# Cross attention's first scores multiplied inside the projection's last steps, late query copies set back

**Profiler page.** One profiled execution on the slowest core, in us unless ns is written; L12 is line 12 of the kernel. 1 busy time (PEld: TensorE's weight loads), 2 busy tenths in 40 slices (PEclk: granted clock), 3 DMA queues, 4 the chain that ended last, 5 costly groups with the idle time before them and its releaser, 6 DMA issues. The chain is left out here.

```text
span 740.0 us, 15806 instructions
## 1 busy us (share of the span) xinstructions
PE 672.8 (91%) x5509; PEld 452.3 (61%) x5514; DVE 584.0 (79%) x1142; ACT 421.1 (57%) x1324; POOL 384.4 (52%) x340
## 2 busy tenths in 40 slices
PE   8997899997666799999997999799999999999987
PEld 5674677786334454444445776476777777776754
DVE  4667899766889766676767898988888898889787
ACT  2667878655668312222348785365656565665675
POOL 1502755292345244333695553566666778777412
PEclk9999999999989799999999999999999999999999
DMA  8564000200000233410000000023422212121001
GB/s 242 157 191 179 1 2 2 81 21 1 1 2 0 74 98 107 178 36 1 22 23 1 2 2 1 22 65 102 134 90 61 64 46 66 45 65 24 1 8 51
DMA packets 33606, 41.96 MB, mean 57 GB/s; under 512 B 15104, under 2 KB 23296, under 8 KB 32640
## 3 DMA queue, kind: packets, MB, share of 16 engines
q1 hardware_dynamic: 32304, 39.95, 18.0%
q10 hardware_dynamic: 1232, 1.11, 0.5%
HBM read 40.00 MB, written 1.05 MB: 55 GB/s over the span
## 5 line engine op out<-in xcount | busy, mean ns | idle before, releaser
L2414 POOL TENSOR_TENSOR ra_direct<-ra_direct,ra_crossed 128x512 f32<-128x512 f32 x64 | 81.2, 1269 | 71.0 <-DVE ra_crossed L2600 70.7
L2600 DVE SCALAR_TENSOR_TENSOR ra_crossed<-bank,ra_bias,ra_sin 64x512 f32<-64x512 f32 x128 | 96.0, 750 | 1.9
L1816 POOL TENSOR_TENSOR r_turned<-r_times_a,r_times_b 128x1024 f32<-128x1024 f32 x24 | 56.4, 2350 | 65.0 <-DVE r_times_b L2038 65.0
L799 POOL TENSOR_TENSOR c_probs<-c_probs,c_inverse 128x512 f32<-128x512 f32 x32 | 33.2, 1039 | 59.6 <-DVE c_inverse L826 59.6
L2549 ACT ACTIVATE ra_probs_t<-bank 64x256 f32<-64x256 f32 x64 | 24.2, 378 | 61.2 <-PE bank L2488 60.8
L2557 ACT ACTIVATE ra_probs<-ra_masked,ra_neg_max 128x64 f32<-128x64 f32 x128 | 43.0, 336 | 18.3 <-DVE ra_neg_max L2620 17.9
L763 ACT ACTIVATE c_probs<-bank,c_neg_max 128x128 f32<-128x128 f32 x128 | 45.5, 382 | 13.1 <-DVE c_neg_max L817 13.1
L2124 POOL TENSOR_TENSOR ra_w_lo<-ra_raw,ra_w_hi 128x768 f16<-128x768 f32 x32 | 52.7, 1646 | 0.0
L58 PE MATMUL bank<-xt_hi,ra_w_hi 128*128 128x512 f16 x128 | 49.3, 385 | 0.9 <-PEq L1760 0.9
L58 PE MATMUL bank<-xt_lo,ra_w_hi 128*128 128x512 f16 x128 | 49.0, 383 | 0.0
L58 PE MATMUL bank<-xt_hi,ra_w_lo 128*128 128x512 f16 x128 | 49.0, 383 | 0.0
(11 more groups left out here) (311 smaller groups left out, 2211.9 us busy)
## 6 DMA issues: line engine op xcount, KB each, us to landing
ra_raw<-l_attn_w_dram SPq DMA_DIRECT2D x32, 384.0 KB, 3.1
wq<-l_wq_dram SPq DMA_DIRECT2D x16, 256.0 KB, 3.2
wo<-l_wo_dram SPq DMA_DIRECT2D x16, 256.0 KB, 3.9
wkcq<-l_wkcq_dram SPq DMA_DIRECT2D x16, 192.0 KB, 3.4
ra_wo<-l_attn_wo_dram SPq DMA_DIRECT2D x1, 2048.0 KB, 10.8
wqr<-l_wqr_dram SPq DMA_DIRECT2D x16, 96.0 KB, 3.2
x_res<-x_dram ACTq DMA_DIRECT2D x4, 256.0 KB, 4.8
wkv<-l_wkv_dram SPq DMA_DIRECT2D x16, 64.0 KB, 2.9
```

What stands on the lines that cost most here:

```text
L799: nc.gpsimd.tensor_tensor(out=probs[u][:, at, :], in0=probs[u][:, at, :], in1=inverse[u][:, at].unsqueeze(2).broadcast_to([P, HP, L]), op= ...
L1816: nc.gpsimd.tensor_tensor(out=turned[k % 3][:], in0=times_a[k % 2][:], in1=times_b[k % 2][:], op=ALU.add).then_inc(rotated, 1)
L2414: nc.gpsimd.tensor_tensor(out=direct[e][k][:], in0=direct[e][k][:], in1=crossed[k][:], op=ALU.add).then_inc(roped, 1)
L2600: ins = nc.vector.scalar_tensor_tensor(dst[out_lo:out_lo + rows].rearrange("p t (b s) -> p (t b) s", b=2), src[lo:lo + rows], bias[e][lo:l ...
```

**Timings so far.**

- time, median of 3 runs: 746.51 us (743.38 to 746.92)
- profiled execution: time, span: 741.63 us, 740.0 us
- TensorE busy: 672.8 us (91%)
- VectorE busy: 584.0 us (79%)
- ScalarE busy: 421.1 us (57%)
- GpSimd busy: 384.4 us (52%)
- mean granted TensorE clock: 0.979

**Computes.**

```python
q_hk = (hidden_q @ Wq.T).reshape(b, s, H, K)
q_big = jnp.einsum('bshk,hkq->bshq', q_hk, w_kc_q)
kv_rope = kv_c * cos[None] + _rotate_half(kv_c) * sin[None]
q_r = jnp.einsum('bshq,hqr->bhsr', q_big, W_qr)
k_r = jnp.einsum('bld,hdr->bhlr', kv_rope, W_kr)
scores = jnp.einsum('bhsr,bhlr->bhsl', q_r, k_r)
attn = jax.nn.softmax(scores, axis=-1)
ctx_c = jnp.einsum('bhsl,bld->bhsd', attn, kv_rope)
ctx_lat = jnp.einsum('bhsd,hkd->bshk', ctx_c, w_kc_kv)
out = ctx_lat.reshape(b, s, H * K) @ Wo.T
```

**Change tried.** In step n = 6 of the projection, after the last pair's weights are folded, TensorE multiplies batch 0's scores of heads 0 to 7 and then projects the last pair's first half, which goes to bank 2; the second halves of pairs 6 and 7 go to banks 4 and 5. The order of the four last projections becomes (6,0), (7,0), (6,1), (7,1), and `place` counts them so. VectorE takes the last pair's folded weights ahead of the copy of (6,0), the maxima of batch 0's heads 0 to 7 ahead of the copy of (7,0), and sets the low copies of (6,1) and (7,1) behind the first and second batch of cross attention. ScalarE runs the first exponentials ahead of the copy of (6,1), and copies (7,1) behind batch 1's exponentials. Batch 1's maxima on VectorE stand ahead of batch 0's second reciprocal, and TensorE gets three multiplications of 512 columns behind batch 1's scores whose result isn't used (`busy`). Layer 1's cross attention uses the same functions with its order unchanged.

```diff
--- before.py
+++ after.py
@@ -237,7 +237,17 @@
         step(n, n % 2, n // 2, n + 1 < PAIRS)
 
 
-def latent_query_steps(nc, g, tag, done, first_bank, products=1):
+def place(n, half):
+
+    early, late = (PAIRS - 1, 0), (PAIRS - 2, 1)
+    if (n, half) == early:
+        return 2 * (PAIRS - 2) + 1
+    if (n, half) == late:
+        return 2 * (PAIRS - 2) + 2
+    return 2 * n + half
+
+
+def latent_query_steps(nc, g, tag, done, query_bank):
 
 
     m = g.m
@@ -245,15 +255,15 @@
     HD = P // 2
 
     def high(act, n, u, half):
-        act.wait_ge(done, products * (2 * n + half + 1))
-        src = g.bank[first_bank + half][:].rearrange("p (b s) -> p b s", b=BH)
+        act.wait_ge(done, place(n, half) + 1)
+        src = query_bank(n, half)[:].rearrange("p (b s) -> p b s", b=BH)
         for e in range(2):
             nc.scalar.activation(m.q_stack[0:HD, half * BH:(half + 1) * BH, 2 * n + e, :],
                                  src[e * HD:(e + 1) * HD], ACT.Copy).then_inc(hi_done, 1)
 
     def low(dve, n, u, half):
-        dve.wait_ge(hi_done, 2 * (2 * n + half) + 2)
-        src = g.bank[first_bank + half][:].rearrange("p (b s) -> p b s", b=BH)
+        dve.wait_ge(hi_done, 2 * place(n, half) + 2)
+        src = query_bank(n, half)[:].rearrange("p (b s) -> p b s", b=BH)
         for e in range(2):
             at = (slice(half * BH, (half + 1) * BH), 2 * n + e)
             nc.vector.tensor_tensor(m.q_stack[HD:P, at[0], at[1], :], src[e * HD:(e + 1) * HD],
@@ -381,7 +391,12 @@
         m_done, m_hi, m_lo = g.sem("p0_m_done"), g.sem("p0_m_hi"), g.sem("p0_m_lo")
         o_done, o_high, o_kept = g.sem("p0_o_done"), g.sem("p0_o_high"), g.sem("p0_o_kept")
         q_done = g.sem("p0_q_done")
-        lat = latent_query_steps(nc, g, "p0", q_done, 4)
+        LAST_BANKS = {(PAIRS - 1, 0): 2, (PAIRS - 2, 1): 4, (PAIRS - 1, 1): 5}
+
+        def query_bank(n, half):
+            return g.bank[LAST_BANKS.get((n, half), 4 + half)]
+
+        lat = latent_query_steps(nc, g, "p0", q_done, query_bank)
         bank_a = g.bank[0][0:Q2, 0:4 * DC].rearrange("p (h c d) -> p h c d", h=2, c=2)
         bank_b = g.bank[1][:, 0:2 * DC].rearrange("p (h d) -> p h d", h=2)
         bank_m = g.bank[2][:, 0:CC * P].rearrange("p (c n) -> p c n", c=CC)
@@ -396,7 +411,7 @@
         room = {"ctx_lo": [left[:, v * PAIRS * P:(v + 1) * PAIRS * P].rearrange("p (n b s) -> p n b s", n=PAIRS, b=2)
                            for v in range(2)]}
         att = cross_attention_steps(nc, g, own, "c0", ((0, 1), (6, 7), (2, 3), 4, 5),
-                                    (lat.lo_done, 4 * PAIRS - 2, 4 * PAIRS), room, weights)
+                                    (lat.lo_done, 4 * PAIRS - 4, 4 * PAIRS), room, weights)
         x_loaded, ident_loaded = [g.sem(f"x_loaded{q}") for q in range(2)], g.sem("ident_loaded")
         block = own.enter_context(nc.Block())
 
@@ -484,18 +499,24 @@
                 if isinstance(n, int) and n == 0:
                     pe.wait_ge(ln.ready, (half + 1) * ln.ready_count // 2)
                 pe.wait_ge(m_lo, n + 1)
-                wait(pe, lat.lo_done, 2 * (2 * n + half - 1))
+                if (n, half) == (PAIRS - 2, 1):
+                    pe.wait_ge(lat.lo_done, 2 * place(PAIRS - 2, 0) + 2)
+                elif n < PAIRS - 1:
+                    wait(pe, lat.lo_done, 2 * (2 * n + half - 1))
+                elif half:
+                    pe.wait_ge(lat.lo_done, 2 * place(PAIRS - 3, 1) + 2)
                 factors = []
                 for c in range(CC):
                     xs = [x[:, c, half * TH:(half + 1) * TH, :] for x in (m.xt_hi, m.xt_lo)]
                     factors += split_factors(fold_hi[u][:, c, :], fold_lo[u][:, c, :], *xs)
-                accumulate(nc, g.bank[4 + half][:], factors).then_inc(q_done, 1)
+                accumulate(nc, query_bank(n, half)[:], factors).then_inc(q_done, 1)
 
             def step(n, u, i, more):
                 v = 1 - u
                 if more:
                     multiply_b(n + 1, v)
-                project(n, u, 0)
+                if more:
+                    project(n, u, 0)
                 if isinstance(n, int) and n == 0:
                     for k in (2, 3):
                         ln.transpose(pe, k)
@@ -504,6 +525,9 @@
                     multiply_o(n + 1, v)
                 if later(n):
                     multiply_a(n + 2, u, i + 2)
+                if n == PAIRS - 2:
+                    att.score(pe, 0, (0,))
+                    project(PAIRS - 1, v, 0)
                 project(n, u, 1)
                 if n in KEY_GROUPS:
                     keys.tensor(pe, KEY_GROUPS[n])
@@ -521,7 +545,8 @@
                 ln.transpose(pe, k)
             multiply_a(1, 1, 1)
             pair_loop(step)
-            att.tensor(pe)
+            att.score(pe, 0, (1,))
+            att.tensor(pe, 1)
 
         @block.scalar
         def _(act):
@@ -548,7 +573,7 @@
                 v = 1 - u
                 if more:
                     keep_b(n + 1)
-                lat.high(act, n, u, 0)
+                    lat.high(act, n, u, 0)
                 if isinstance(n, int) and n == 0:
                     for k in (2, 3):
                         ln.high(act, k)
@@ -557,7 +582,11 @@
                     keep_o(n + 1)
                 if later(n):
                     keep_a(n + 2)
-                lat.high(act, n, u, 1)
+                if n == PAIRS - 2:
+                    lat.high(act, PAIRS - 1, v, 0)
+                    att.exponentials(act, 0, 0)
+                if more:
+                    lat.high(act, n, u, 1)
                 if isinstance(n, int) and n in KEY_GROUPS:
                     keys.scalar(act, KEY_GROUPS[n])
 
@@ -575,7 +604,11 @@
                 ln.high(act, k)
             keep_a(1)
             pair_loop(step)
-            att.scalar(act)
+            att.exponentials(act, 0, 1)
+            for q in range(2):
+                att.exponentials(act, 1, q)
+            lat.high(act, PAIRS - 1, 1, 1)
+            att.scalar(act, 2)
 
         @block.vector
         def _(dve):
@@ -590,16 +623,22 @@
                                         ALU.subtract).then_inc(o_kept, 1)
 
             def step(n, u, i, more):
-                lat.low(dve, n, u, 0)
+                if n == PAIRS - 2:
+                    keep_m(n + 1, 1 - u)
+                if more:
+                    lat.low(dve, n, u, 0)
                 if isinstance(n, int) and n == 0:
                     for k in (2, 3):
                         ln.low(dve, k)
+                if n < PAIRS - 2:
+                    keep_m(n + 1, 1 - u)
                 if more:
-                    keep_m(n + 1, 1 - u)
                     keep_o(n + 1)
-                if n == PAIRS - 1:
-                    att.peak(dve, 0)
-                lat.low(dve, n, u, 1)
+                if n == PAIRS - 2:
+                    att.peak(dve, 0, (0,))
+                    lat.low(dve, PAIRS - 1, 1 - u, 0)
+                elif more:
+                    lat.low(dve, n, u, 1)
                 if isinstance(n, int) and n in KEY_GROUPS:
                     keys.vector(dve, KEY_GROUPS[n])
 
@@ -614,7 +653,15 @@
             for k in (0, 1):
                 ln.low(dve, k)
             pair_loop(step)
-            att.vector(dve, 1)
+
+            def between(j):
+                if j == 1:
+                    lat.low(dve, PAIRS - 2, 0, 1)
+                if j == 2:
+                    lat.low(dve, PAIRS - 1, 1, 1)
+
+            att.peak(dve, 0, (1,))
+            att.vector(dve, 1, between, ahead=True)
     return att.ln
 
 
@@ -671,11 +718,11 @@
         for i in range(TILES + 3):
             step(i, i % 2, i < TILES, 1 <= i <= TILES, 2 <= i <= TILES + 1)
 
-    def score(pe, j):
+    def score(pe, j, parts=(0, 1)):
         u = j % 2
         if j in (0, BH):
-            pe.wait_ge(queries, first_ready if j == 0 else all_ready)
-        for q in range(2):
+            pe.wait_ge(queries, all_ready if j else first_ready if 1 in parts else 4 * (PAIRS - 2))
+        for q in parts:
             wait(pe, exped, 2 * j + q - 3)
             for n in range(HP):
                 at = 2 * (q * HP + n)
@@ -697,7 +744,7 @@
             pe.wait_ge(turn_kept, 2 * b + 2)
             pe.wait_ge(keys_kept, b + 1)
             wait(pe, mix_kept, b)
-            if b == 0 and begun:
+            if b == 0:
                 pe.wait_ge(queries, all_ready - 2)
             for e in range(2):
                 mm = nc.tensor.matmul(mix_view[e * DC:(e + 1) * DC], keys[u][:],
@@ -734,6 +781,10 @@
                 mm = nc.tensor.matmul(out_bank[t], lo, m.out_hi[:, n, :], start=False, stop=(n == PAIRS - 1))
             mm.then_inc(out_done, 1)
 
+        def busy(count):
+            for _ in range(count):
+                nc.tensor.matmul(g.bank[turns[0]][:], m.kvt_hi[:, 0, :], m.kvt_hi[:, 0:4, :], start=True, stop=True)
+
         def step(i, v, head, middle, tail):
             for u in range(2):
```

(12 more changed lines are left out.)

**Predicted.** The prediction took one chain tying the engines in cross attention, maxima behind the previous batch's reciprocals, as the bound. An earlier start less late copies gave about 2.6 us off 746.5; it stated 743.7 us, range 740.8 to 746.6.

**Outcome.** The kernel now needs 0.6% less time.

The changed kernel took 740.28 us (median of 5 runs, 738.64 to 742.42) against 744.02 us of the kernel before (median of 5 runs, 741.57 to 746.92): a ratio of 0.994 with a 95% interval of 0.9919 to 0.9961 (the ratios given here are not quotients of two medians; that would be 0.995). Two executions of the later runs stand far above all others, 1399.96 us of one kernel and 757.91 us of the kernel before, and are left out of every time given here.

A forecast was written before the change was run, and what follows sets the result against it.

The forecast's parts named there:

- The start of the exponentials: Cross attention, batch 0: heads 0 to 7 need pairs 0 to 3 alone, so exponentials start at about 60.6 us, 3.9 earlier.
- the 0.98 us for which TensorE waited for a bank: Last pair's query projection before cross attention: claimed to delay batch 0's scores, with the first exponential at 64.47 us.
- How much of it stays: Batches 2 and 3: after two late copies and two late subtractions, batch 3 starts 2.0 to 2.9 us earlier than 76.30.
- the sum: Whole kernel: about 2.6 us off 746.5, with nothing added for the clock and extra multiplications filling idle time.
- the pace of 4.22 us a batch: Cross attention, 16 batches in a row: an earlier first batch's win should reach the end of the stage.
- The clock: TensorE's granted clock of 0.57 after 64 to 68 us: dip mostly goes but lies beside the chain, nothing added.
- the level that the sum was taken from: Whole kernel before the change: 746.5 us, from which about 2.6 us were taken off.
- the other side: Late copies hold back VectorE and transposes, each by 1.41 us, and TensorE's order adds a stall: near 748 us; slower 0.09.

**Why the forecast was close in the stage and missed the time.**

**Main cause.** The change makes the kernel faster by about 2.85 us because cross attention's chain of maxima, exponentials and reciprocals starts earlier and the copies that used to stand in it now run behind its first batches. From the first multiplication of pair 6's projection to ScalarE's last context copy the stage took 81.10 us before and 78.25 and 78.15 us after in two executions. That is 0.38% of 745 us, and 12 runs gave a ratio of 0.9962 (0.9943 to 0.9982); their medians differ by 3.35 us.

**The start of the exponentials** was forecast at 60.6 us on the scale of the kernel before, where the stage begins at 54.21 us: 3.9 us earlier. Measured: 6.38 us into the stage, which is 54.21 + 6.38 = 60.59. The size is right; the forecast gives no working for it, so that it fits to 0.01 us is luck. One reading beside it was wrong: the 0.98 us for which TensorE waited for a bank were put into the chain to the first scores. That wait stands ahead of the last pair's second half, which batch 0 doesn't need. Its scores waited for the subtraction of the first half, whose projection had waited 0.38 us for the pair's folded weights:

```profile
58.87 0.39 PE L58 MATMUL bank<-xt_hi,fold_hi 128*128 128x512 f16 x1 [0.38 <-DVE fold_lo L584]
...
61.62 1.41 DVE L259 TENSOR_TENSOR l_q_stack<-bank,l_q_stack 64x512 f16<-64x512 f32 x2 [0.44 <-ACT l_q_stack L251]
...
63.09 0.23 PE L58 MATMUL bank<-kvt_hi,l_q_stack 128*128 128x128 f16 x1 [0.30 <-DVE l_q_stack L259]
```

**How much of it stays.** The forecast gave batch 2 at 69.1 us and batch 3 at 73.4 to 74.3, and laid the loss to the two late copies of 1.21 us on ScalarE and the two late subtractions of 1.41 us on VectorE. It doesn't show how these durations give the times: at the old distance batch 3 would start at 72.43 us, and either pair in full on top of it gives 74.85 or 75.25. Measured on the same scale were 68.84 and 73.36 us, a lead of 2.94 us at batch 3, which is the early end of its range; the sum took 2.6 us. So 0.94 us of the 3.88 were lost up to batch 3, where the forecast allowed 1.0 to 1.9. The second subtraction made batch 3 wait 1.13 us, where 0.83 us of waiting stood before. What batch 3 had won, the last batch still had, but for 0.09 us: 2.85 us, so that the pace of 4.22 us a batch did pass the lead on.

**The clock was rightly left out of the sum.** Before, the granted clock fell to 0.57 between 68 and 72 us, behind 2.81 us in which TensorE waited. With that gap filled by unused multiplications the clock stayed at 1.00, and the stage still took 81.20 us; with the three unused multiplications of the change taken away it took 78.13 us, also at 1.00. A mean between 0.5 and 1 is a mixture in time: between 69 and 71 us it reads 0.50, and from 71.9 us on 1.00, and multiplications of 128 columns started 0.107 us apart at 0.50 and 0.056 at 1.00. The Trainium skill, "TensorE: Matmul & The Clock Gate", section "What's actually happening", has the clock at either 1.2 or 2.4 GHz, and these two distances agree with it.

**The step that failed is the level that the sum was taken from.** The forecast subtracted 2.6 us from 746.5 us, the median of three runs whose own spread was 743.38 to 746.92 us. Two more runs brought that median to 744.02 us, and seventeen later runs of the kernel before had 744.75, so the forecast and its whole range lay about 1.8 us too high. From 744.75 the same sum gives 742.15 us, and a range as wide as the forecast's, 2.9 us to either side, would hold the measured time. The sum has a slip of its own as well: 746.5 less 2.6 is 743.9, and the forecast says 743.7. The first five runs of the changed kernel were low in turn: 740.28 us against 741.40 us of the twelve after them. The 0.52 us below the range are no more than what these two make. Whether the later stages add or take back a little can't be told: from the last context copy to the end the profiled executions scatter from 603.99 to 606.96 us, and the interval of the twelve runs leaves 1.3 to 4.2 us for the whole gain.

**The loss that was feared as the other side** was that late copies hold VectorE up. It is real where the copies stay ahead: with the early scores kept and both last copies put back in front of heads 8 to 15, the stage took 82.56 us, 1.46 more than before the change, and the kernel was no faster (1.0014, 0.9994 to 1.0033). ScalarE then waited 2.41 us for maxima behind 2.85 us of subtractions. About 0.56 us of that loss went with the clock: with more filling of TensorE's gap it fell less, and the stage took 82.00 us, in one execution.

**Which part makes the gain.** The forecast told the gain as an earlier start alone and counted the late copies only as its price. The runs show them as a source too. With the copies set back and the early scores taken away, the stage took 79.53 us, so 1.57 of the 2.85 us were still won: batch 0 started only 1.03 us earlier than before the change, but batch 1 2.14 us. With the copies set back, the early scores add 1.28 us; with the copies left in front, they come with a loss of 1.46 us. With all else of the change kept, the place of the copies is worth 82.56 - 78.25 = 4.31 us, the clock's share in it. So the two are one change: a head start is worth what the engine behind it is free to take. The order of the last projections with its third bank, and the maxima of batch 1 ahead of a reciprocal, were in all of these and were not tried alone, so their share of the 1.57 us stays open.

**What to carry to other kernels.**

Where one stage hands over to the next, list what each engine does in program order up to the first results of the new stage, and put the work that only later batches need behind those: an early start on one engine alone can be lost on the next. The Trainium skill, "Perfetto Trace Analysis", section "Optimization Strategy", says that a kernel whose busiest engine changes over time may gain if such stretches are interleaved; the runs agree with 2.85 us, but here only with the copies moved too. Measure a small change by the stretch that it acts on, with both ends in the trace: that stretch repeated within 0.1 us in two executions of the changed kernel, where whole times scattered by about 5 us.

**What the runs showed of the hardware that was not expected.**

TensorE's clock falls at many places of this kernel and not only in the stage that was changed: in all eight profiled executions between 196 and 212 us, between 240 and 256 and between 468 and 488, in six of them near 400 and in seven near 712, at slightly different moments each time. The same eight multiplications took 1.09 us in one execution and 1.98 us in another, and with it went 0.54 us of the lead. The landing of the second half of x at the start also varied, and held VectorE for between nothing and 1.77 us in the eight executions.
